# Sixteen-head folded attention: one query product and one output product for two heads, row sums spread over 64 partitions, and other places for both

## What was changed

The query weights of two heads lie side by side, so that one product gives both heads' queries, one head in each half of the partitions; ScalarE copies them in four pieces to `q_a`, and VectorE subtracts in two. Row sums are taken by a product with 64 columns of ones for each head, which spreads them over the partitions as `acc` has its heads; `acc` is multiplied by their reciprocals (taken in two halves), and one product sums both heads into the output. Q1 goes from 5.5 to 3.3 in a step's 13 units, N from 3.2 to 5.65. The memset of `wvo` falls away.

```diff
@@ -826,8 +826,6 @@
                     if op["g"] == 0:
                         for n in range(1, G):
                             nc.gpsimd.memset(q16[:, n, :, :], 0.0).then_inc(zeroed, 1)
-                        if first:
-                            nc.gpsimd.memset(g.wvo[:, :, :, :], 0.0)
                 elif k == "KD":
                     i, n = 2 * op["g"] - 2 + op["half"], HALVES[op["half"]][1]
 
@@ -1185,7 +1183,7 @@
         mx, negm = sb("mx", [P, QT, HG, NP_]), sb("negm", [P, QT, HG], F16)
         prob = sb("prob", [P, PB, 2 * N])
         sum_w, total = sb("sum_w", [P, 2, 2 * N]), sb("total", [P, 2, N])
-        acc, rec = sb("acc", [P, 2, S]), sb("rec", [P, 2, QT, HG])
+        acc, rec = sb("acc", [P, 2, S]), sb("rec", [P, 2, S])
         warm = sb("warm", [P, 1])
         ps_s, ps_m = [pb(f"ps_s{i}", [P, 2 * N]) for i in range(SB)], [pb(f"ps_m{i}", [P, 512]) for i in range(MB)]
         ps_o, ps_w = pb("ps_o", [P, 512]), pb("ps_w", [P, 512])
@@ -1193,7 +1191,8 @@
         rstd_done, xn_done, turned, xnT_done = sem("rstd_done"), sem("xn_done"), sem("turned"), sem("xnT_done")
         qk, ex, pv, mm, mr, nm = sem("scores"), sem("exped"), sem("pv"), sem("maxmm"), sem("maxed"), sem("negmax")
         mj, mf, qc = sem("side"), sem("side_free"), sem("q_cast")
-        ac, xs, sp_ = sem("acc_out"), sem("x_added"), sem("summed")
+        ac, sp_ = sem("acc_out"), sem("summed")
+        inverted, normed = sem("inverted"), sem("normed")
 
         LEAD = 4.5
         timed = []
@@ -1202,7 +1201,7 @@
             window = base - KT - LEAD
             f = dict(s=s, par=s % 2, par4=s % 4)
             q1, q2 = dict(kind="Q1", **f), dict(kind="Q2", **f)
-            timed += [(window - 3, q1), (window - 2.9, dict(kind="Q1D", **f)), (base - LEAD - 0.1, dict(kind="MF", **f)), (base - LEAD + 0.2, q2)]
+            timed += [(window - 5.2, q1), (window - 5.1, dict(kind="Q1D", **f)), (base - LEAD - 0.1, dict(kind="MF", **f)), (base - LEAD + 0.2, q2)]
             pieces = [(j, q, k) for j in range(HG) for k in range(NP_) for q in range(QT)]
             for i, (j, q, k) in enumerate(pieces):
                 timed.append((window + i * KT / len(pieces), dict(kind="M", j=j, q=q, piece=k, first=i == 0, queries=q1, **f)))
@@ -1210,12 +1209,13 @@
             after = [6.6] * 4 + ([12.6] * 3 if s < G - 1 else [10.55, 10.55, 12.6])
             for k in range(NCH):
                 timed += [(base + 2 * k - 2, dict(kind="S", chunk=k, queries=q2, **f)), (base + after[k], dict(kind="PV", chunk=k, **f))]
-            timed += [(base + KT - 0.35, dict(kind="A", **f)), (base + KT + 3.2, dict(kind="N", **f)), (base + KT + 11.2, dict(kind="O", **f))]
+            timed += [(base + KT - 0.35, dict(kind="A", **f)), (base + KT + 5.65, dict(kind="N", **f)), (base + KT + 6.65, dict(kind="N2", **f)),
+                      (base + KT + 6.66, dict(kind="AN", **f)), (base + KT + 11.2, dict(kind="O", **f))]
         timed += [(KT * (1 + s) + 1, dict(kind="H", part=s)) for s in range(4)]
         incs = {"H": {}, "S": dict(qk=1, ex=1), "PV": dict(pv=1), "M": dict(mm=1, mr=1), "MF": dict(nm=1),
-                "Q1": dict(mj=1, mf=1, qc=1), "Q1D": {}, "Q2": dict(mj=1, mf=1), "A": dict(ac=1),
-                "N": dict(mj=1, mf=1), "O": dict(mj=1, mf=1, xs=QT * HG)}
-        plan = Plan(timed, incs, dict(qk=0, ex=SB, pv=PB, mm=0, mr=MB, nm=0, mj=0, mf=1, qc=0, ac=0, xs=0))
+                "Q1": dict(mj=1, mf=HG, qc=2 * HG), "Q1D": {}, "Q2": dict(mj=1, mf=1), "A": dict(ac=1),
+                "N": dict(mj=1), "N2": dict(mf=1), "AN": {}, "O": dict(mj=1, mf=1)}
+        plan = Plan(timed, incs, dict(qk=0, ex=SB, pv=PB, mm=0, mr=MB, nm=0, mj=0, mf=1, qc=0, ac=0))
         sides = {(op["kind"], op["s"]): op for op in plan.steps if op["kind"] in ("N", "O")}
 
         def height(op):
@@ -1286,14 +1286,13 @@
                         keep_busy()
                 elif k in ("Q1", "Q2", "N", "O"):
 
-                    pe.wait_ge(mf, at(op, "mf", 1))
+                    pe.wait_ge(mf, at(op, "mf", incs[k].get("mf", 0)))
                     if k == "Q1":
                         if op["s"] == 0:
 
                             pe.wait_ge(xnT_done, 1)
-                        for j in range(HG):
-                            r = nc.tensor.matmul(ps_w[:, j * S:(j + 1) * S], wqk[:, op["s"] * HG + j, :, :].rearrange("p k c -> p (k c)"),
-                                                 g.xnT[:, 0, :], start=True, stop=True)
+                        heads = wqk[:, op["s"] * HG:(op["s"] + 1) * HG, :].rearrange("p j c -> p (j c)")
+                        r = nc.tensor.matmul(ps_w[:, 0:S], heads, g.xnT[:, 0, :], start=True, stop=True)
                     elif k == "Q2":
 
                         pe.wait_ge(nm, at(op, "nm"))
@@ -1304,16 +1303,15 @@
                     elif k == "N":
 
                         pe.wait_ge(sp_, (op["s"] + 1) * SUMS)
+                        for j in range(HG):
+                            r = nc.tensor.matmul(ps_w[DC * j:DC * j + DC, 0:S], g.ones[:, 0:DC], total[:, op["par"], j * S:(j + 1) * S],
+                                                 start=True, stop=True)
+                    elif k == "O":
+
+                        pe.wait_ge(normed, op["s"] + 1)
                         for q in range(QT):
-                            for j in range(HG):
-                                c0 = j * S + q * P
-                                r = nc.tensor.matmul(ps_w[:, q * HG + j:q * HG + j + 1], total[:, op["par"], c0:c0 + P], g.ones[:, 0:1], start=True, stop=True)
-                    elif k == "O":
-
-                        pe.wait_ge(ac, op["s"] + 1)
-                        for q in range(QT):
-                            r = nc.tensor.matmul(ps_w[:, q * HG * D:(q + 1) * HG * D], acc[:, op["par"], q * P:(q + 1) * P],
-                                                 wvo[:, op["s"], :, :].rearrange("p j d -> p (j d)"), start=True, stop=True)
+                            r = nc.tensor.matmul(ps_w[:, q * D:(q + 1) * D], acc[:, op["par"], q * P:(q + 1) * P],
+                                                 wvo[:, op["s"], :], start=True, stop=True)
                     r.then_inc(mj, 1)
 
             plan.run(emit)
@@ -1347,7 +1345,9 @@
                 elif k == "Q1":
 
                     act.wait_ge(mj, at(op, "mj"))
-                    nc.scalar.activation(q_a[:, op["par4"], :], ps_w[:, 0:N], ACT.Copy).then_inc(qc, 1)
+                    for j, half in ((0, 0), (1, 1), (0, 1), (1, 0)):
+                        nc.scalar.activation(q_a[DC * half:DC * half + DC, op["par4"], j * S:(j + 1) * S],
+                                             ps_w[DC * j:DC * j + DC, 0:S], ACT.Copy).then_inc(qc, 1)
                 elif k == "Q2":
 
                     act.wait_ge(mj, at(op, "mj"))
@@ -1408,32 +1408,32 @@
                     nc.vector.tensor_reduce(negm[:, :, :], mx[:, :, :, :], AX.X, ALU.max, negate=True).then_inc(nm, 1)
                 elif k == "Q1D":
 
-                    dve.wait_ge(qc, at(op, "qc"))
-
-                    nc.vector.scalar_tensor_tensor(q_b[0:DC, op["par4"], :], q_a[0:DC, op["par4"], :], g.cols[0:DC, 5:6],
-                                                   ps_w[0:DC, 0:N], ALU.mult, ALU.add).then_inc(mf, 1)
+                    for j in range(HG):
+
+                        dve.wait_ge(qc, at(op, "qc", HG - 1 - j))
+                        nc.vector.tensor_tensor(q_b[0:DC, op["par4"], j * S:(j + 1) * S], ps_w[DC * j:DC * j + DC, 0:S],
+                                                q_a[DC * j:DC * j + DC, op["par4"], j * S:(j + 1) * S], ALU.subtract).then_inc(mf, 1)
                 elif k == "N":
 
                     dve.wait_ge(mj, at(op, "mj"))
-                    nc.vector.reciprocal(rec[:, op["par"], :, :].rearrange("p q j -> p (q j)"), ps_w[:, 0:QT * HG]).then_inc(mf, 1)
+                    nc.vector.reciprocal(rec[:, op["par"], 0:P], ps_w[:, 0:P]).then_inc(inverted, 1)
+                elif k == "N2":
+                    nc.vector.reciprocal(rec[:, op["par"], P:S], ps_w[:, P:S]).then_inc(mf, 1)
+                elif k == "AN":
+
+                    dve.wait_ge(inverted, op["s"] + 1)
+
+                    dve.wait_ge(mf, at(op, "mf"))
+
+                    dve.wait_ge(ac, op["s"] + 1)
+                    nc.vector.tensor_tensor(acc[:, op["par"], :], acc[:, op["par"], :], rec[:, op["par"], :], ALU.mult).then_inc(normed, 1)
                 elif k == "O":
 
                     dve.wait_ge(mj, at(op, "mj"))
-
-                    dve.wait_ge(mf, at(sides["N", op["s"]], "mf"))
                     if op["s"] == 0:
 
                         dve.wait_ge(xn_done, NT + 1)
-                    for j in range(HG):
-                        for q in range(QT):
-                            if j or op["s"]:
-
-                                dve.wait_ge(xs, op["s"] * QT * HG + j * QT + q - 1)
```

(15 more changed lines are left out.)

## The computation

```python
qh = (q @ Wq).reshape(B, N, 16, 64).transpose(0, 2, 1, 3)
kh = (kv @ Wk).reshape(B, M, 16, 64).transpose(0, 2, 1, 3)
vh = (kv @ Wv).reshape(B, M, 16, 64).transpose(0, 2, 1, 3)
attn = softmax(einsum('bhnd,bhmd->bhnm', qh, kh) * 64 ** -0.5)
out = einsum('bhnm,bhmd->bhnd', attn, vh).transpose(0, 2, 1, 3).reshape(B, N, 1024)
x = x + out @ Wo + bo        # q = layernorm(x), kv = the context
```

## Baseline

| what | value |
|---|---|
| median time, 3 runs | 546.55 us (545.52 to 546.74) |
| the profiled execution's own time; its span | 546.26 us; 544.4 us |
| TensorE busy over the span | 476.6 us (88%) |
| VectorE, ScalarE, GpSimd busy | 327.9, 308.6, 312.9 us |
| first and last exponential of the part that is changed | start at 172.4 and 307.1 us |
| reciprocal of 4 values a partition (mean) | 183 ns |
| reciprocal of 16 values a partition, another part (mean) | 258 ns |
| GpSimd memset of `wvo` in the first attention | 1.799 us at 16.9 us |

### Its profile

One profiled execution on the slowest core, in us unless ns is written; L12 is line 12 of the kernel. 1 busy time (PEld: TensorE's weight loads), 2 busy tenths in 40 slices (PEclk: granted clock), 3 DMA queues, 4 the chain that ended last, 5 costly groups with the idle time before them and its releaser, 6 DMA issues. The chain is left out here.

```text
span 544.4 us, 10541 instructions; the slowest of 8 cores (537.2 to 544.4 us)
## 1 busy us (share of the span) xinstructions
PE 476.6 (88%) x4056; PEld 276.7 (51%) x4056; DVE 327.9 (60%) x732; ACT 308.6 (57%) x496; POOL 312.9 (57%) x241
## 2 busy tenths in 40 slices
PE   6799999868878999999999778895978999998585
PEld 4445555527323555555555467643644555555363
DVE  5588888149658465656562047244736888881563
ACT  5677898733513454535444415334657778997453
POOL 3899588317001887788778900040538997992034
PEclk8899999965569999999999959696979999999688
DMA  6200032050010000000000000001020001320000
GB/s 144 88 3 2 22 82 79 8 121 2 0 40 0 1 1 1 1 0 2 1 0 2 1 12 1 1 2 42 1 55 9 2 3 44 85 84 25 1 1 10
DMA packets 10108, 13.34 MB, mean 25 GB/s; under 512 B 3382, under 2 KB 5569, under 8 KB 9931
## 3 DMA queue, kind: packets, MB, share of 16 engines
q1 hardware_dynamic: 9899, 12.27, 8.7%
q10 hardware_dynamic: 160, 0.41, 0.3%
HBM read 12.54 MB, written 0.13 MB: 23 GB/s over the span
## 5 line engine op out<-in xcount | busy, mean ns | idle before, releaser
L748 DVE TENSOR_REDUCE a_mx<-a_ps_m 128x1 f32<-128x512 f32 x192 | 122.6, 685 | 29.1 <-PE a_ps_m L507 28.2
L635 ACT ACTIVATE a_prob<-a_ps_s 128x1024 f32<-128x1024 f32 (+1 forms) x112 | 105.2, 960 | 23.4 <-PE a_ps_s L464 19.6
L1403 DVE TENSOR_REDUCE a_mx<-a_ps_m 128x1 f32<-128x400 f32 (+1 forms) x128 | 68.9, 570 | 41.0 <-PE a_ps_m L1283 39.7
L1346 ACT ACTIVATE a_prob<-a_ps_s 128x1024 f32<-128x1024 f32 (+1 forms) x56 | 53.5, 962 | 52.2 <-PE a_ps_s L1260 52.0
L1453 POOL TENSOR_TENSOR a_sum_w<-a_sum_w,a_prob 128x1024 f32<-128x1024 f32 x32 | 75.2, 2351 | 8.7 <-ACT a_prob L1346 5.0
L507 PE MATMUL a_ps_m<-a_k,a_q 128*128 128x512 f16 (+1 forms) x256 | 70.7, 339 | 0.5 <-DVE a_mx L748 0.5
L464 PE MATMUL a_ps_s<-a_q,a_k 128*128 128x512 f16 (+1 forms) x208 | 63.2, 381 | 1.3 <-ACT a_q L667 0.7
L484 PE MATMUL a_ps_o<-a_prob,a_v 128*9 128x128 f32 (+1 forms) x1664 | 54.5, 273 | 0.0
L484 PEld LDWEIGHTS a_ps_o<-a_prob,a_v 128*9 128x9 f32 (+1 forms) x1664 | 40.7, 90 | 16.6 <-issue 16.2
L1272 PE MATMUL a_ps_o<-a_prob,ctx_v 128*64 128x256 f32 (+1 forms) x416 | 48.7, 383 | 0.0
L1449 POOL TENSOR_TENSOR a_sum_w<-a_prob 128x1024 f32<-128x1024 f32 x8 | 18.8, 2345 | 46.9 <-ACT a_prob L1346 46.9
(11 more groups left out here) (387 smaller groups left out, 851.4 us busy)
## 6 DMA issues: line engine op xcount, KB each, us to landing
a_raw_w<-in_f_wg SPq DMA_DIRECT2D x7, 256.0 KB, 4.6
a_raw_w<-in_f_wu SPq DMA_DIRECT2D x7, 256.0 KB, 3.1
a_raw_w<-in_f_wd SPq DMA_DIRECT2D x7, 256.0 KB, 3.0
weights<-in_f_we SPq DMA_DIRECT2D x1, 512.0 KB
weights<-in_a_wq SPq DMA_DIRECT2D x1, 512.0 KB, 5.7
weights<-in_a_wo SPq DMA_DIRECT2D x1, 512.0 KB, 7.6
weights<-in_f_w SPq DMA_DIRECT2D x2, 256.0 KB, 2.8
ctx_v<-in_ctxV SPq DMA_DIRECT2D x1, 416.0 KB, 5.5
```

Of the source, the lines that this page charges most:

```text
L635: nc.scalar.activation(prob[0:n, m % PB, 0:width], op["slot"][0:n, 0:width], ACT.Exp).then_inc(ex, 1)
L748: nc.vector.reduce_max(mx[:, op["par"], op["j"], op["piece"]:op["piece"] + 1], bank[:, 0:n], AX.X).then_inc(mr, 1)
L1346: nc.scalar.activation(prob[0:n, m % PB, 0:width], ps_s[m % SB][0:n, 0:width], ACT.Exp).then_inc(ex, 1)
L1403: nc.vector.reduce_max(mx[:, op["q"], op["j"], op["piece"]:op["piece"] + 1], ps_m[(op["count"]["mm"] - 1) % MB][:, 0:n], AX.X).then_inc(mr, 1)
```

## Forecast, written ahead of the run

TensorE was taken to set the pace: 1.0 us saved a step against a 1.7 us wait in six steps (+4 us), start +0.5, end 1.5 back, sum +3 us. Forecast 549 us, range 539 to 554.

## Timing with the edit

The kernel now needs 3.7% more time.

The changed kernel takes 566.37 us (median of 4 runs, 565.59 to 567.20), the kernel before 546.03 us beside it: a ratio of 1.0372, 95% interval 1.0353 to 1.0391. It is 20.3 us slower, where 549 us was forecast.

The account below looks back on a forecast made before the run.

Parts of the forecast that it names:

- The direction and the chain: Queries' new place: four ScalarE copies and VectorE's subtraction delay a maximum, third product waits 1.7 us; slower, chance 0.52.
- +0.7 us each: Six loop steps that make queries: net loss per step, from a 1.7 us wait against 1.0 us saved.
- the sum of +3 us: Whole kernel: +4 us from six steps, some 0.5 us at the start, 1.5 us given back at the end.
- the granted clock of 1.00: TensorE, 238 to 254 us before the change: busy 15.87 us of 16 at this clock, taken as setting the pace.
- About 0.2 us less: Row sums per two-head step: about 1.1 us becomes 0.48 us for four products plus the tile shape changes.
- The last two steps and the end give back 1.5 us: End of the changed attention: 1.5 us saved, wide reciprocals taking most of what shorter products save there.
- 0.43 and 0.4 us less: TensorE, each step: joint query product saves about 0.43 us, output product with half the columns about 0.4 us.
- The time named for the other side: Copies find ScalarE free, maxima run ahead, wait under half a microsecond: about 6 us faster, 540.5 us; chance of faster 0.37.

## Afterwards

### Why the prediction was wrong

**The main cause** of the 20.3 us is the new place of the query products: in front of three maximum products instead of in front of the long run of value products. Their copies and subtraction there hold up VectorE's maxima, and TensorE waits 11.6 us in all for a free bank, where it waited 0.5 us. With all new forms kept and the queries put in front of the short value run (and the output product behind it) the changed attention took 167.4 us instead of 183.2 us, mean of the cores. With all old products kept and only the queries and sums at their new places it took 177.7 us instead of 168.6. Of the 14.6 us that this part lost, at least 5.6 us are TensorE's lower clock behind the waits: with the waits filled by products whose values are not used, the clock stayed at 1.00 in the steps and the part took 177.6 us. On the slowest core 5.5 us more came from the attention of the third layer, at the low clock; why is open.

**The direction and the chain were right.** The prediction said that four copies on ScalarE and two subtractions on VectorE would stand in front of a maximum, and that with two banks the third maximum product would wait 1.7 us, for six steps. The trace after has the chain in that order. TensorE waits 1.47 us at full clock in a step without other work on ScalarE and 1.9 to 2.2 us in the four others. The forecast of a slower kernel was thus right for its own reason.

**The net cost of a step was mis-sized.** "+0.7 us each" held for the one disturbed step that stayed at full clock (18.93 for 18.12 us, +0.81). With the waits filled, steps took 19.2 to 19.6 us, +1.1 to +1.5, of which the filling itself is 0.3 in the shortest. In four of the six ScalarE also copies `ctx_hi` (0.87 us), an operation that the prediction had not looked for and that stands in front of the four copies. In place of the sum of +3 us the attention lost up to 9.0 us at full clock; on core 7 it was 3.4 us ahead of the first addition of an output, 5.4 us in the four steps behind it, and nothing in the rest.

**The step that failed most: the clock was left out.** The sum took every product at the granted clock of 1.00 that the kernel before showed, also after a new wait. Behind a wait of 1.9 us the score products took 0.63 instead of 0.38 us, for some 3 to 7 us at a time, three or four times on a core in the steps. The Trainium skill, "TensorE: Matmul & The Clock Gate", section "What's actually happening", says that the throttled state is the default and that activity releases it; the trace agrees with its two levels and the fall behind the waits, but not where, in the third layer's attention, the clock stayed at 0.50 for 25 us with TensorE busy 23.7 us of them. The low clock behind the waits cost at least 5.6 us on the mean core, but not the same on each: the attention took 181.5 us on one core and 186.2 us on another, where all were within 0.4 us before. The metric is the slowest core, so the spread counts too: spans were 537.2 to 544.4 us before and 555.4 to 565.2 us after. The mean core lost 16.1 us, the slowest 20.8. What set the slowest one (core 1) apart was not the changed attention alone (184.5 us, mean 183.2) but the third layer's attention: 34.5 us at the low clock, where the other seven took 29.0 to 29.4.

**"About 0.2 us less" for the sums overlooked what they leave behind.** Their product got shorter by that much, 0.59 us for 0.81, but it left a place between two pairs of maxima where TensorE would have waited for VectorE anyway. In the six steps with queries, their product took over this gap: the pair of maxima and the queries took 1.01 us together, as long as the pair alone. In the two others the gap was left empty, and there the sign was wrong. With the old products and only the places changed, the stretch from the fifth to the sixth output addition, which makes no queries, took 17.65 us for 17.09. With the new forms, and the queries moved away from the gap too, putting the sums back there took the step from 17.72 to 17.32 us and the changed attention from 167.4 to 164.6 us. The kernel fell from 550.1 to 543.3 us (two separate comparisons with the kernel before, ratios 1.0073 and 0.9940), but the larger part of that is the attention of the third layer, 29.3 us for 33.6. A shorter product saves time only where TensorE is the one that others wait for.

**"The last two steps and the end give back 1.5 us" did not come.** From the fifth addition of an output to the last, at its end, took 42.04 us before and 41.97 us after (core 7): the shorter products were given back by the gap of the sums and, at the very end, by two reciprocals of 0.9 us and the scaling. The sizes of the query and output products, 0.43 and 0.4 us less, were as said (the output product takes 0.44 us of TensorE for 0.86).

**The range** of 539 to 554 us rested on waits alone. The 9.0 us at most that were lost at full clock would alone have brought some 555 us, at its edge; with the clock's 5.6 us and the slow third attention of the slowest core it was far outside. The time named for the other side, 540.5 us with the wait hidden, is near what the forms did with the queries moved and the sums put back: 543.3 us, with the changed attention at 164.6 us for 168.6.

**Open:** why the attention of the third layer, with the same code, took 28.7 us on average before, 29.9 us after, and 33.6 and 33.2 us in the kernels with the queries moved and with the waits filled, but 29.3 us with the queries moved and the sums' product back between the maxima. Its trace shows the clock at 0.50 for longer (a 25 us stretch at 0.50 instead of 0.84 on one core), on one core of the changed kernel and on six in each of the two others. What in the parts ahead decides it was not tried, and so 4 to 5 us of those two kernels' times are not explained.

### What to carry to other kernels

Before an operation is moved, follow its consumers on every engine that works in order: what stands behind them there, and which bank does the mover's own engine need next? A short chain of 2.5 us (copies, subtraction) belongs beside work that doesn't need those engines, here a run of value products, and what an operation leaves behind may be a gap that was waiting time already. Where the bounding engine is TensorE, a new wait of 1 to 2 us is to be priced with the slower products behind it, and for the slowest of all cores.

### What the runs showed of the hardware

- TensorE's clock fell behind waits as short as about 1.1 us that came once in each step of 18 us: with the places alone changed the waits on maxima were at most 1.1 us, 5.5 us in all, and the granted clock fell to 0.89 in two of the 16 us stretches of core 7. It did not fall on every core: with the same waits two of the eight stayed at 1.00, and their attention took 174.5 and 174.7 us, where the five that fell most took 179.1 or 179.2. With the longer waits of the changed kernel filled, it stayed at 1.00 in the steps.
- A busy TensorE can stay at the low clock: on one core of the changed kernel it was at 0.50 for a stretch of 25 us in which it was busy 23.7 us. With the same code there another core had 0.78.
- The multiplication of `acc` by its reciprocals on VectorE (128x256 float32, both inputs in SBUF) took 0.43 us while GpSimd was idle. In the median of the eight steps it took 1.86 us, at most 2.26 us; in this timeline of core 7 it took 1.63 us while GpSimd added rows:

```profile
316.18 9.84 POOL L1453 TENSOR_TENSOR a_sum_w<-a_sum_w,a_prob 128x1024 f32<-128x1024 f32 x4
...
317.20 1.63 DVE L1429 TENSOR_TENSOR a_acc<-a_acc,a_rec 128x256 f32<-128x256 f32 x1
...
331.93 0.43 DVE L1429 TENSOR_TENSOR a_acc<-a_acc,a_rec 128x256 f32<-128x256 f32 x1
```

  The Trainium skill, "GPSIMD Engine Reference", section "Specifications", says that GpSimd shares its SBUF interfaces with VectorE and that the two contend when a VectorE instruction has two SBUF inputs; these rows agree. The maxima, which read PSUM, stayed at 0.57 us.
- A reciprocal of 128 values a partition takes 0.90 to 0.96 us, against 0.183 us for 4 values: some 6 us per thousand values a partition, several times the cost of an addition (0.42 us for 256 values).
